# GNN layers on TensorE: 26 state transposes replaced by VectorE squares and transfers through HBM

### What is the reference?

```python
def gru(inp, h):
    gi = inp @ w_ih.T + b_ih
    gh = h @ w_hh.T + b_hh
    i_r, i_z, i_n = jnp.split(gi, 3, axis=-1)
    h_r, h_z, h_n = jnp.split(gh, 3, axis=-1)
    r = sigmoid(i_r + h_r)
    z = sigmoid(i_z + h_z)
    n = tanh(i_n + r * h_n)
    return (1.0 - z) * n + z * h

A = (adj != 0).astype(x.dtype)           # 64 x 128 x 128
h = jnp.maximum(layernorm(x), 0.0)
for i in range(3):
    m = einsum('bnd,de->bne', h, weight[i])
    aggr = einsum('bst,bsd->btd', A, m)
    h = gru(aggr, h)
out = x + h
```

### Which lines change?

The order of the steps puts most layers five steps apart. A state of layer 1 or 2 whose layer below was made at least five steps earlier is no longer turned by TensorE and copied by ScalarE: VectorE turns it in squares (state_squares), SyncE writes it to a scratch in HBM and reads it back in four parts, in runs of 128 bytes, into nat. TensorE still turns the six other states. The stores of the output move from SyncE's queue to ScalarE's, in two slots with two transfers each; SyncE's program goes by periods of three steps. The stages of layer 0 keep their work and move by a slot or two. Parts of the diff that only rename (h_squares is now out_squares, quadrant, half_columns) are left out.

```diff
-    order = [(0, 0), (0, 1), (0, 2), (1, 0), (1, 1), (0, 3), (2, 0), (1, 2), (2, 1)]
-    for i in range(4, GROUPS - 2):
-        order += [(l, i - l) for l in range(L)]
+    order = [(0, 0), (0, 1), (0, 2), (1, 0), (1, 1), (0, 3), (2, 0), (1, 2)]
+    for i in range(4, GROUPS):
+        order += [(0, i), (2, i - 3), (1, i - 1)]
     F = GROUPS - 1
-    order += [(0, F - 1), (1, F - 2), (0, F), (2, F - 3), (1, F - 1), (1, F), (2, F - 2), (2, F - 1), (2, F)]
+    order += [(1, F), (2, F - 2), (2, F - 1), (2, F)]
...
     def by_transfer(n):
-        return order[n][0] == 0 and order[n][1] >= TURNED
+        l, g = order[n]
+        return n - at[(l - 1, g)] >= FAR if l else g >= TURNED
...
-    STATISTICS, NORMALISE, SQUARES, TAKE = 8, 6, 4, 2
-    THIRD = {STATISTICS: 1, NORMALISE: 2, SQUARES: 3, TAKE: 4}
-    STORE_SQUARES = 4
-    FIRST = 3 * L + 2
+    STATISTICS, AGGREGATE, NORMALISE, SQUARES, HIGH_PART, LOW_PART = 8, 7, 5, 3, 2, 1
+    CLOSER = {(TURNED, STATISTICS): 1, (TURNED, AGGREGATE): 1, (TURNED, NORMALISE): 2, (TURNED, SQUARES): 3,
+              (TURNED, HIGH_PART): 4,
+              (TURNED + 1, STATISTICS): 2, (TURNED + 1, AGGREGATE): 2}
+    STORE_SQUARES, RESIDUAL, STORE = 2, 3, (4, 5)
...
-    bounce = [nc.dram_tensor(f"bounce{p}", (P, COLS), f32, kind="Internal").ap() for p in range(2)]
-    bounce_by_quadrant = [d.rearrange("(j b) (g i a) -> i b g j a", b=SQ, g=PER, a=SQ) for d in bounce]
...
+    def scratch(name):
+        return nc.dram_tensor(name, (P, COLS), f32, kind="Internal").ap()
+    rows_scratch = [scratch(f"rows_scratch{p}") for p in range(2)]
+    state_scratch = {l: scratch(f"state_scratch{l}") for l in (1, 2)}
...
-            def store(g, p):
-                sp.wait_ge(squares_ready, g + 1)
-                for i in range(QUADS):
-                    sp.dma_start(out_blocks[i][:, bass.ts(g, PER), :, :], quadrant(x_squares[p], i)).then_inc(stored[p], 16)
-            def transfer(g, p, count):
-                sp.wait_ge(relu_squares_made, g - 2)
-                sp.dma_start(bounce[p][:, :], relu_squares[p][:, :]).then_inc(bounce_written[p], 16)
-                sp.wait_ge(bounce_written[p], 16 * count)
-                for i in range(QUADS):
-                    sp.dma_start(quadrant(h[0][p], i), bounce_by_quadrant[p][i]).then_inc(h0_loaded[p], 16)
+            def write_rows(g, p):
+                sp.wait_ge(relu_squares_made, g - TURNED + 1)
+                sp.dma_start(rows_scratch[p][:, :], relu_squares[:, :]).then_inc(rows_written, 16)
+            def read_rows(g, p):
+                sp.wait_ge(rows_written, 16 * (g - TURNED + 1))
+                for q in range(QUADS):
+                    sp.dma_start(quadrant(h[0][p], q), quadrant_columns(rows_scratch[p], q)).then_inc(h0_loaded[p], 16)
+            def write_state(l, g):
+                sp.wait_ge(state_squares_made[l], g + l - TURNED + 1)
+                sp.dma_start(state_scratch[l][:, :], state_squares[l][:, :]).then_inc(state_written[l], 16)
+            def read_state(l, g):
+                sp.wait_ge(state_written[l], 16 * (g + l - TURNED + 1))
+                for q in range(QUADS):
+                    sp.dma_start(quadrant(nat[l], q), quadrant_columns(state_scratch[l], q)).then_inc(nat_loaded[l], 16)
+            def again_squares(g, p, count):
+                sp.wait_ge(stored[p], 16 * QUADS * count)
+                load_squares(g, p)
...
-            for g in range(PROLOGUE):
+            for g in range(TURNED + 2):
                 load_after(g, g % 2)
-                if g >= TURNED:
-                    transfer(g, g % 2, (g - 1) // 2)
-                if g in (1, 2):
-                    load_squares(g - 1, g - 1)
-                if g == 7:
-                    again_squares(2, 0, 1)
-                if g >= 6:
-                    store(g - 6, g % 2)
-            with sp.Fori(0, (LOADS - PROLOGUE) // 2) as it:
-                for p in range(2):
-                    g = 2 * it + (PROLOGUE + p)
-                    load_after(g, p)
-                    transfer(g, p, it + (3 + p))
-                    again_squares(2 * it + (PROLOGUE - 5 + p), 1 - p, it + (1 + p))
-                    store(2 * it + (PROLOGUE - 6 + p), p)
-            for g in range(LOADS, F - 2 + 6):
-                if g <= F:
-                    transfer(g, g % 2, (g - 1) // 2)
-                if g - 5 < F - 2:
-                    again_squares(g - 5, (g - 5) % 2, (g - 7) // 2 + 1)
-                store(g - 6, g % 2)
+            def period(i, p, again):
+                if not isinstance(i, int):
+                    rows = residuals = upper = middle = loads = True
+                else:
+                    rows, residuals, upper = i + 1 <= F, 2 <= i - 4 < F - 2, 1 <= i - 2 <= F - 2
+                    middle, loads = i <= F - 1, i + 5 <= F
+                if rows:
+                    write_rows(i + 1, 1 - p)
+                if residuals:
+                    again_squares(i - 4, p, again)
+                if rows:
+                    read_rows(i + 1, 1 - p)
+                if upper:
+                    write_state(2, i - 2)
+                    read_state(2, i - 2)
+                if middle:
+                    write_state(1, i)
+                if loads:
+                    load_after(i + 3, 1 - p)
+                if middle:
+                    read_state(1, i)
+            BEGIN, END = 7, F - 4
+            load_squares(0, 0)
+            load_squares(1, 1)
+            for i in range(TURNED - 1, BEGIN):
+                period(i, i % 2, (i - 4) // 2)
...
+            def store(st, part):
+                act.wait_ge(out_ready, st.g + 1)
+                for q in range(part * QUADS // len(STORE), (part + 1) * QUADS // len(STORE)):
+                    act.dma_start(out_blocks[q][:, bass.ts(st.g, PER), :, :], quadrant(x_squares[st.parity], q)) \
+                        .then_inc(stored[st.parity], 16)
...
-                for st in first_steps(s, it, TAKE):
-                    transferred_hi(st)
+                third = s == at[(0, TURNED)] - 1
+                if third:
+                    transferred_hi(Step(s + 1, it))
...
+                for part, behind in enumerate(STORE):
+                    for st in leaving(s, it, behind):
+                        store(st, part)
...
+                for st in first_steps(s, it, HIGH_PART):
+                    if not third:
+                        transferred_hi(st)
...
+            def square_state(st):
+                dve.wait_ge(h_done[st.l - 1], st.g + 1)
+                dve.wait_ge(aggregated[st.l], st.g)
+                dve.transpose(state_squares[st.l][:, :], state(st.l, st)[:, :]).then_inc(state_squares_made[st.l], 1)
...
+                for st in first_steps(s, it, SQUARES):
+                    square_rows(st)
+                for st in far_steps(s, it):
+                    square_state(st)
+                for st in leaving(s, it, STORE_SQUARES):
+                    square_out(st)
...
-                    rows = nat[st.ring]
-                    pe.wait_ge(nat_done[st.l], st.g + 1)
+                    rows, columns = nat[st.l], graph_columns
+                    if by_transfer(st.n):
+                        pe.wait_ge(nat_loaded[st.l], 16 * QUADS * transfers(st))
+                    else:
+                        pe.wait_ge(nat_done[st.l], turned(st))
```

More of the change, by code:

```diff
@@ L44, in gnn_residual_kernel @@
     TURNED = 3
+    FAR = 5
     def transpose_slot(n):
@@ L100, in gnn_residual_kernel @@
         out_rows = [sb(f"out_rows{p}", [P, COLS]) for p in range(2)]
+        state_squares = {l: sb(f"state_squares{l}", [P, COLS]) for l in (1, 2)}
+        out_squares = [sb(f"out_squares{p}", [P, COLS]) for p in range(2)]
         x_squares = [sb(f"x_squares{p}", [P, COLS]) for p in range(2)]
-        h_squares = [sb(f"h_squares{p}", [P, COLS]) for p in range(2)]
         ident = sb("ident", [P, P])
@@ L123, in gnn_residual_kernel @@
         relu_nat = [sb(f"relu_nat{p}", [P, COLS]) for p in range(2)]
-        relu_squares = [sb(f"relu_squares{p}", [P, COLS]) for p in range(2)]
-        nat = [sb(f"nat{k}", [P, COLS]) for k in range(RING)]
+        relu_squares = sb("relu_squares", [P, COLS])
+        nat = {l: sb(f"nat{l}", [P, COLS]) for l in (1, 2)}
         g_hi = [sb(f"g_hi{k}", [P, COLS], f32r) for k in range(RING)]
@@ L150, in gnn_residual_kernel @@
         adj_loaded = [sem(f"adj_loaded{p}") for p in range(2)]
-        x_squares_loaded = [sem(f"x_squares_loaded{p}") for p in range(2)]
         stored = [sem(f"stored{p}") for p in range(2)]
@@ L154, in gnn_residual_kernel @@
         w_loaded, wih_loaded, whh_loaded, b_loaded = sem("w_loaded"), sem("wih_loaded"), sem("whh_loaded"), sem("b_loaded")
-        bounce_written = [sem(f"bounce_written{p}") for p in range(2)]
+        rows_written = sem("rows_written")
+        state_written = {l: sem(f"state_written_{l}") for l in (1, 2)}
         h0_loaded = [sem(f"h0_loaded{p}") for p in range(2)]
```

(148 more changed lines are left out.)

21 lines of the change are left out of this document (8 added, 13 removed).

### What did one profiled run look like?

The page is one execution under the profiler, slowest core; times in us unless marked ns, Lnnn a source line. Parts: engine busy times, 40 slices in busy tenths (PEclk is TensorE's granted clock), DMA queues, the critical chain, the costliest instruction groups (busy, mean ns, idle before and its releaser), DMA issues.

```text
span 285.1 us, 5138 instructions
## 1 busy us (share of the span) xinstructions
PE 272.2 (95%) x1437; PEld 227.0 (80%) x1437; DVE 211.3 (74%) x463; ACT 192.6 (68%) x345; POOL 154.5 (54%) x130
## 2 busy tenths in 40 slices
PE   7895998999999999999999999999999999999991
PEld 7683686888888888888888888888888888888880
DVE  3968876695977877886987877788667775665575
ACT  3673885867668686867678686866877747656632
POOL 2533547365274858466464857465745756543530
PEclk9999999999999999999999999999999999999996
DMA  8392051405025163534527163533416064220023
GB/s 214 90 219 79 1 127 57 113 0 140 10 68 121 42 107 110 94 90 96 124 64 156 40 108 113 88 97 84 66 51 98 37 110 80 32 37 2 2 39 109
DMA packets 104740, 23.65 MB, mean 83 GB/s; under 512 B 83984, under 2 KB 103056, under 8 KB 104720
## 3 DMA queue, kind: packets, MB, share of 16 engines
q1 hardware_dynamic: 103920, 23.02, 37.3%
q10 hardware_dynamic: 800, 0.39, 0.5%
HBM read 15.80 MB, written 7.60 MB: 82 GB/s over the span
## 4 chain that ended last, share of the span: by engine, by line
PE 81%; DVE 7%; DMA 3%; issue 3%; ACT 3%; POOL 1%; SPq 1%; DVEq 0%; ACTq 0%; POOLq 0%
PE ps_g L903 14%; PE ps_r L910 7%; PE ps_r L912 7%; PE ps_r L911 7%; PE ps_z L912 7%; PE ps_z L910 7%; PE ps_z L911 7%; PE ps_t L855 5%; PE ps_hn L910 4%; PE ps_in L910 3%; PE ps_hn L912 3%; PE ps_in L911 3%; PE ps_in L912 3%; PE ps_hn L911 3%; DMA x_all<-in_x_dram 1%
## 5 line engine op out<-in xcount | busy, mean ns | idle before, releaser
L393 POOL TENSOR_TENSOR zd<-z,zd 128x512 f32<-128x512 f32 x47 | 60.1, 1279 | 48.4 <-DVE zd L719 48.1
L706 DVE SCALAR_TENSOR_TENSOR rh<-ps_hn,bh,r 128x512 f32<-128x512 f32 x48 | 36.0, 751 | 47.9 <-ACT r L529 43.4
L399 POOL TENSOR_TENSOR h_lo<-h,h_hi 128x512 fp32r<-128x512 f32 x30 | 38.9, 1297 | 44.5 <-ACT h_hi L569 44.5
L554 ACT ACTIVATE ps_n<-rh,bi 128x512 f32<-128x512 f32 x47 | 32.5, 692 | 16.0 <-DVE rh L712 16.0
L569 ACT CAST h_hi<-h 128x512 fp32r<-128x512 f32 x30 | 18.6, 622 | 34.2 <-DVE h L725 34.1
L529 ACT ACTIVATE r<-ps_r,b_rz 128x512 f32<-128x512 f32 x48 | 32.9, 686 | 10.1 <-PE ps_r L912 9.9
L719 DVE TENSOR_TENSOR zd<-h,ps_n 128x512 f32<-128x512 f32 x46 | 31.5, 684 | 10.2 <-ACT ps_n L554 7.7
L903 PEld LDWEIGHTS ps_g<-mask_all,nat 128*128 128x128 f32 x256 | 33.0, 191 | 5.3 <-ACT nat L505 3.1
L903 PE MATMUL ps_g<-mask_all,nat 128*128 128x128 f32 (+1 forms) x256 | 34.2, 276 | 1.0 <-ACT nat L505 1.0
L697 DVE TENSOR_TENSOR g_lo<-ps_g,g_hi 128x512 fp32r<-128x512 f32 x48 | 33.0, 689 | 1.9 <-ACT g_hi L523 1.7
L523 ACT CAST g_hi<-ps_g 128x512 fp32r<-128x512 f32 x48 | 28.1, 585 | 8.2 <-PE ps_g L903 8.2
(11 more groups left out here) (117 smaller groups left out, 631.4 us busy)
## 6 DMA issues: line engine op xcount, KB each, us to landing
x_all<-in_x_dram SPq DMA_DIRECT2D x16, 256.0 KB, 3.0
adj_raw<-in_adj_dram SPq DMA_DIRECT2D x16, 256.0 KB, 3.3
x_squares<-in_x_dram SPq DMA_DIRECT2D x52, 64.0 KB, 2.3
bounce<-relu_squares SPq DMA_DIRECT2D x13, 256.0 KB, 2.0
h<-bounce SPq DMA_DIRECT2D x52, 64.0 KB, 2.6
out_dram<-x_squares SPq DMA_DIRECT2D x52, 64.0 KB, 2.0
out_dram<-out_rows SPq DMA_DIRECT2D x2, 256.0 KB, 2.5
out_dram<-relu_nat SPq DMA_DIRECT2D x1, 256.0 KB, 2.6
```

The costliest lines, as they stand in the source:

```text
L393: pool.tensor_tensor(zd[st.ring][:, :], z_sb[st.ring][:, :], zd[st.ring][:, :], ALU.mult) \
L399: pool.tensor_tensor(h_lo[st.l + 1][st.parity][:, :], state(st.l + 1, st)[:, :], h_hi[st.l + 1][st.parity][:, :].bitcast(f32), ALU.subtract) \
L554: act.activation(ps_n[st.n % 2][:, :], rh[st.ring][:, :], ACT.Tanh, bias=bi[:, 2:3]).then_inc(n_done[st.l], 1)
L706: dve.scalar_tensor_tensor(out=rh[st.ring][:, :], in0=ps_hn[:, :], scalar=bh[:, 2:3], in1=r_sb[st.ring][:, :], op0=ALU.add, op1=ALU.mult). ...
```

### What were the times without the change?

| | |
|---|---|
| Median of 3 runs | 287.48 us (286.92 to 288.83) |
| Profiled execution, its own time | 286.88 us |
| Its span | 285.1 us |
| Granted TensorE clock, mean | 0.992 |
| TensorE (PE) busy | 272.2 us, 95% |
| VectorE (DVE) busy | 211.3 us, 74% |
| ScalarE (ACT) busy | 192.6 us, 68% |
| GpSimd (POOL) busy | 154.5 us, 54% |
| Chain that ended last | PE 81%, DVE 7%, DMA 3%, issue 3%, ACT 3% |
| DMA packets | 104740, of which 83984 under 512 bytes; 23.65 MB |

### What was predicted before the run?

TensorE's instruction stream was taken as the limit: 287.5 us less 11.2 us (26 states at 0.43 us) gives 276.3 us, plus about 2 us of waits for VectorE: 278 us, range 274.5 to 285.5.

### What happened to the run time?

The kernel now needs 1.5% more time.

The changed kernel takes 292.86 us (median of 4 runs, 291.06 to 293.08) against 288.15 us for the kernel before on the same chip: 1.015 of it, 95% interval 1.009 to 1.021. The forecast was 278 us, range 274.5 to 285.5. The profiled execution took 292.95 us, its span is 291.2 us.

A forecast was written before the change was run, and what follows sets the result against it.

The forecast's parts named there:

- the price of the transposes: TensorE's stream, aggregation to next ps_in product: 0.43 us less for each of 26 states without transposes, 11.2 us in all.
- the DMA share: DMA engines: two writes and eight more reads per three steps raise the share from 0.42 to near 0.75.
- the landing of one read: Added state reads of 64 KB in short runs: each takes 2.6 us, as reads of this kind did before.
- The step that failed: State transfers: some 2 us write and 2.6 us reads against 9 us available, so they should mostly arrive in time.
- this very way to a slower kernel: SyncE's in-order queue waits out writes: reads 1.3 us late in 13 periods, 17 us added, near 293 us; slower 0.10.
- The term that was mis-sized: VectorE, 94% busy with 26 more stream transposes, makes TensorE wait 0.04 us a step, about 2 us in all.

### Why was the prediction wrong?

**The main cause.** In the changed kernel SyncE's queue takes 16.3 to 17.7 us, 16.9 on average, for one pass through its program for three steps, without waiting for data, and holds the loop back. For every three steps the change put two writes of 256 KB, the waits for their landings (22.2 us from 110 to 215 us, 13 times) and eight reads of 64 KB into a queue that issues in order. Four such reads take 2.6 us to issue, and the median write lands after 2.9 us there. TensorE alone would need 15.25 us for three steps without transposes; the kernel before took 16.11 us with two states turned in them, the changed one takes 16.67 us. The second cause lies right under the first and would alone have eaten the gain: two small VectorE operations, the mask and var_eps, take longer beside GpSimd, and hold three steps at 16.27 us. The kernel before took 288.15 us and the changed one 292.86 us. Taking away the queue's waits for the states' writes gave 291.88 us, of which 4.2 us are a delay at the start that the edit itself brought; putting stream transposes of like length in the place of mask and var_eps gave 291.25 us; both together gave 281.72 us, 2.4% faster than before, with three steps in 15.44 us. The two limits do not add up, the longer one holds, so each repair alone shows little.

**Right: the price of the transposes.** The forecast had 0.43 us for each of 26 states, 11.2 us in all. The steps without them take 5.08 instead of 5.53 us wherever nothing else holds TensorE, in three kernels before step 13, in one of them nearly throughout.

**Right: the DMA share, and the landing of one read.** The forecast said a share near 0.75; it is 0.71 from 110 to 215 us. A read lands in 2.7 us where 2.6 was taken. The busy DMA engines by themselves are not the limit: with both causes gone TensorE was never idle from 110 to 145 us, at a share of 0.80.

**The step that failed.** The forecast held the way of one state (a write of some 2 us, reads of 2.6 us) against the 9 us that the state has, and concluded that the reads should mostly arrive. So it put the transfers at nothing in its sum. It never added up what the one queue has to do in 15.3 us: in the trace, two states at 5.2 and 5.8 us (write, landing, four issues; the loads lie inside one of the landings), 2.2 and 2.7 us for the four reads of x_squares and of the rows, and 0.7 us for the write of the rows make 16.6 us. The queue's timeline in the kernel before would have given 14.4 us for the same items (four reads in 2.64 us three times, x_squares in 1.97 us, two writes that land after 2.05 us, 0.36 us for the rows' write) and the gaps between them: under 15.3 us, but with next to no room. The rest is mostly a second thing that the forecast had wrong: the two states' writes land after 2.5 and 3.0 us here and not after 2.05 us, 1.4 us more. That they land later at the higher DMA share is what the traces show together; no run varied the share alone.

The forecast named this very way to a slower kernel: the queue waits out each write, 1.3 us of lateness in each of 13 periods of three steps, near 293 us, with a chance of 0.10 for anything slower. The measured lateness is 1.4 us a period (16.67 less 15.25) and the kernel took 292.86 us. The 1.3 us were a guess and no sum, so that the number fits so closely is in part luck; and TensorE hardly waited for the states' reads themselves (0.4 us): the queue's lateness reached it mostly through ScalarE, which waits for the reads of layer 0's rows in front of its gates.

**The term that was mis-sized.** VectorE was to cost TensorE 0.04 us a step. With the queue out of the way it costs 0.34 us a step (16.27 less 15.25, over three), most of it in one step of three: 5.9 us instead of 5.1. The forecast's reason, a VectorE that is busy 94% of the time, was not it: with the mask and var_eps replaced by stream transposes of like length, which don't wait for GpSimd, the cost is 0.06 us a step, with VectorE at 87%. The reason is where two small operations came to lie. The mask takes 1.15 instead of 0.38 us and var_eps 0.86 instead of 0.17 us, since GpSimd makes two low parts (h_lo, the rests of the states behind their high parts) one after the other in that slot. Together that is 1.5 us in a slot that also got a stream transpose.

**ScalarE.** It waits 16.6 us for the reads of layer 0's rows, because SyncE's queue is late. Without this wait the kernel takes 288.95 us, so it passes 3.9 us of the lateness on; it is a consequence of the queue (2.2 us are left from 75 to 250 us when the queue doesn't wait for the states' writes). What the stores did on ScalarE was not tried by itself.

**What stays open.** A kernel with fewer reads for a state, or with the states on a second queue, wasn't run, so it isn't shown that the queue's pace follows its issues alone. Nor is it shown why the writes land later than before. The 277.5 us of a kernel with neither cause and no delay at the start are an estimate.

### What carries over to other kernels?

When transfers are added to a queue that issues in order and waits for landings, sum its program for one period, every issue and every wait, and compare that sum with the period hoped for; the slack of a single transfer says nothing on it. Leave room in the sum: the landings of the kernel before can get longer with the traffic that is added. Where a repair doesn't help, look at the times of single steps, early and late, before dropping the theory: two limits of nearly the same length hide each other in the total. And when small VectorE operations are moved, look at what GpSimd does in the new place.

### What did the runs show of the hardware?

- One VectorE operation of 4 elements per partition took 0.17 us or up to 1.26 us, depending on GpSimd: var_eps and the mask (tensor_scalar, one input, SBUF to SBUF) end with or just after GpSimd's operation when they start inside it, and GpSimd's next operation took 1.49 instead of 1.30 us. Stream transposes in the same place took 0.44 and 0.24 us. The Trainium skill, "SBUF — State Buffer", section "Who interferes with whom", has this as an exclusive lock on a port pair that VectorE and GpSimd share: tensor_scalar can take it, in the two-port modes, and whoever issues second is blocked. The trace agrees in the durations (1.15 instead of 0.38 us, 0.86 instead of 0.17 us). The same section of the Trainium skill says that a VectorE instruction with one input in SBUF, outside these modes, does not contend; the 0.44 and 0.24 us of the stream transposes fit that, but no run shows in which mode an operation ran.
- A read of 64 KB in runs of 128 bytes occupies SyncE's queue for 0.64 us (2.60 us for four), and x_squares from the input for about 0.5 us (2.02 us for four). In one pass of 16.6 us through SyncE's program these issues took 9.8 us and the two waits for a write with the issues inside them 5.5 us.
- A write of 256 KB to HBM landed after 2.05 us in the kernel before, at a DMA share of 0.42, and after 2.5 to 3.0 us in the changed kernel's pass shown above, where the share is 0.75. One of the first kind can be taken apart in the trace of the kernel before, because nothing else moved: issued at 144.17 us, its data moved from 144.96 to 145.76 us (0.8 us, so over 300 GB/s), and the queue's wait ended at 146.22 us. The Trainium skill, "DMA: Bandwidth & Descriptors", section "Anatomy of one DMA — SWDGE (gpsimd) path", puts most of some 2 us of fixed cost down to the receipt of the write by the target memory. That section is on transfers that GpSimd issues; in this one of SyncE's only 0.46 us lie behind the data, and 0.79 us ahead of it.
